# Chunk one-hots by source: two of four on ScalarE as one minus a clipped square, all four weighted on GpSimd

## The edit

VectorE makes the source one-hot of chunks 2 and 3 only. For chunks 0 and 1 ScalarE makes it in two steps: `apart`, the square of (source + 1 minus iota), and then Relu(1 - apart), which is 1 where the two are equal and 0 elsewhere, since both are whole numbers. The clip waits for the matmuls of the group that used the buffer before, and is queued behind the clearing of the accumulator. The scaling by the weight goes to GpSimd for all four chunks, in two instructions of two chunks. In the edge record, the source moves from bf16 column 6 to column 7, with column 6 zero, so that columns 6 and 7 read as one float32.

```diff
+        apart = at(CST + 17344, [128, 2, CG // 2, TT], F32, "apart")
...
-            def weighted(k):
-
-                act.wait_ge(ohd_ok, k + 1)
+            def apart_of(k):
+
                 for c in range(CG // 2):
-                    act.activation(mvt[:, k % 2, c, 0:TT + 1], ohd[:, k % 2, c, 0:TT + 1], ACT.Copy,
-                                   scale=rl_b[:, k * CG + c, 0:2].bitcast(F32)).then_inc(mva_ok, 1)
+                    act.activation(apart[:, k % 2, c, :], iota[:, :], ACT.Square, scale=-1.0,
+                                   bias=rl_b[:, k * CG + c, 6:8].bitcast(F32)).then_inc(apart_ok, 1)
+
+            def source_hot(k):
+
+                act.wait_ge(apart_ok, (k + 1) * CG // 2)
+                if k >= 2:
+                    act.wait_ge(ch_mm, k - 1)
+                act.activation(ohs[:, k % 2, 0:CG // 2, :], apart[:, k % 2, :, :], ACT.Relu, scale=-1.0,
+                               bias=ones[:, 0:1]).then_inc(ohsa_ok, 1)
...
                         if k == 0:
-                            weighted(0)
+                            act.wait_ge(adj_sum, 2)
+                            act.wait_ge(rl_in, 16)
+                            apart_of(0)
+                            source_hot(0)
                         if k + 1 < NGR:
-                            weighted(k + 1)
+                            apart_of(k + 1)
                         if 1 <= k < NGR - 1:
                             cleared(k - 1)
+                        if k + 1 < NGR:
+                            source_hot(k + 1)
...
                 pool.wait_ge(ohd_ok, k + 1)
-                nc.gpsimd.tensor_tensor(mvt[:, k % 2, 2:CG, 0:TT + 1], ohd[:, k % 2, 2:CG, 0:TT + 1],
-                                        rl_b[:, k * CG + 2:(k + 1) * CG, 0:2].bitcast(F32).broadcast_to([128, CG - 2, TT + 1]),
-                                        ALU.mult).then_inc(mvp_ok, 1)
+                for c in range(0, CG, 2):
+                    nc.gpsimd.tensor_tensor(mvt[:, k % 2, c:c + 2, 0:TT + 1], ohd[:, k % 2, c:c + 2, 0:TT + 1],
+                                            rl_b[:, k * CG + c:k * CG + c + 2, 0:2].bitcast(F32).broadcast_to([128, 2, TT + 1]),
+                                            ALU.mult).then_inc(mvp_ok, 1)
...
-            def one_hot(k, a, oh, done):
-
-                v.tensor_tensor(oh[:, k % 2, :, 0:TT], iota[:, None, :].broadcast_to([128, CG, TT]),
-                                rl_b[:, k * CG:(k + 1) * CG, a:a + 1].broadcast_to([128, CG, TT]),
+            def one_hot(k, a, oh, chunks, done):
+
+                m = chunks.stop - chunks.start
+                v.tensor_tensor(oh[:, k % 2, chunks, 0:TT], iota[:, None, :].broadcast_to([128, m, TT]),
+                                rl_b[:, k * CG + chunks.start:k * CG + chunks.stop, a:a + 1].broadcast_to([128, m, TT]),
                                 ALU.is_equal).then_inc(done, 1)
+
+            every, rest = slice(0, CG), slice(CG // 2, CG)
...
-                            one_hot(k + 2, 5, ohd, ohd_ok)
+                            one_hot(k + 2, 5, ohd, every, ohd_ok)
...
-                            one_hot(k + 2, 6, ohs, ohs_ok)
+                            one_hot(k + 2, 7, ohs, rest, ohs_ok)
...
-                pe.wait_ge(ohs_ok, k + 1)
                 for c in range(CG):
-                    if c < CG // 2:
-                        pe.wait_ge(mva_ok, k * CG // 2 + c + 1)
-                    else:
-                        pe.wait_ge(mvp_ok, k + 1)
+                    if c == 0:
+                        pe.wait_ge(ohsa_ok, k + 1)
+                    if c == CG // 2:
+                        pe.wait_ge(ohs_ok, k + 1)
+                    if c % 2 == 0:
+                        pe.wait_ge(mvp_ok, k * CG // 2 + c // 2 + 1)
```

More of the change, by code:

```diff
@@ L321, in build @@
         rec_w = sem("rec_w")
-        mva_ok = sem("mva_ok")
+        apart_ok = sem("apart_ok")
+        ohsa_ok = sem("ohsa_ok")
         mvp_ok = sem("mvp_ok")
@@ L728, in _ @@
             nc.gpsimd.tensor_copy(rec_b[:, :, 0:2].bitcast(F32), wc[:, :, None])
-            nc.gpsimd.memset(rec_b[:, :, 7:8], 0.0)
+            nc.gpsimd.memset(rec_b[:, :, 6:7], 0.0)
             steps.then(nc.gpsimd.tensor_copy(rec_b[:, :, 2], wc[:, :]))
@@ L822, in _ @@
                 floor_div(tc[:, a, :], ec[:, a, :], TT)
-                v.scalar_tensor_tensor(out=rec_b[:, :, 6 - a], in0=tc[:, a, :], scalar=-float(TT), in1=ec[:, a, :],
+                v.scalar_tensor_tensor(out=rec_b[:, :, 7 - 2 * a], in0=tc[:, a, :], scalar=-float(TT), in1=ec[:, a, :],
                                        op0=ALU.mult, op1=ALU.add)
@@ L832, in _ @@
             steps.then(v.tensor_copy(later[:, :, :], laterf[:, :, :]))
-            v.tensor_scalar(rec_b[:, :, 5:7], rec_b[:, :, 5:7], 1.0, None, ALU.add)
+            v.tensor_scalar(rec_b[:, :, 5::2], rec_b[:, :, 5::2], 1.0, None, ALU.add)
             def one_hot(b):
@@ L1041, in _ @@
             for k in range(2):
-                one_hot(k, 5, ohd, ohd_ok)
-                one_hot(k, 6, ohs, ohs_ok)
+                one_hot(k, 5, ohd, every, ohd_ok)
+                one_hot(k, 7, ohs, rest, ohs_ok)
             for n in range(2 * NT):
```

## The computation

```python
w_out = segment_sum(edge_w, src);  w_in = segment_sum(edge_w, dst)
c = edge_w * rsqrt(w_out[src] * w_in[dst])
deg_out = clip(segment_sum(ones, src), 1);  deg_in = clip(segment_sum(ones, dst), 1)
xs = x * rsqrt(deg_out)[:, None]
agg = segment_sum(xs[src] * c[:, None], dst) * rsqrt(deg_in)[:, None]
return relu(agg @ W + b)
```

## The kernel as it stood

| | before |
|---|---|
| time, median of three runs | 1572.92 us |
| profiled execution: time / span | 1572.4 us / 1570.6 us |
| TensorE busy (matmul / weight load) | 1377.6 us / 1146.9 us |
| VectorE busy | 946.2 us |
| GpSimd busy | 631.6 us |
| ScalarE busy | 459.9 us |
| source and destination matmuls of the groups, L1463 | 119.5 us in 832 |
| granted TensorE clock, mean | 0.948 |

### Its profile

The page is one execution under the profiler, slowest core; times in us unless marked ns, Lnnn a source line. Parts: engine busy times, 40 slices in busy tenths (PEclk is TensorE's granted clock), DMA queues, the critical chain, the costliest instruction groups (busy, mean ns, idle before and its releaser), DMA issues.

```text
span 1570.6 us, 23032 instructions
## 1 busy us (share of the span) xinstructions
PE 1377.6 (88%) x7624; PEld 1146.9 (73%) x7624; DVE 946.2 (60%) x1951; ACT 459.9 (29%) x969; POOL 631.6 (40%) x565
## 2 busy tenths in 40 slices
PE   1479989899989749999999999658999999999996
PEld 1357868787878537777777777437798798898894
DVE  7976655766455338899966545793635535526431
ACT  2112011212022225665642222302423334324320
POOL 3588888888887852222211111012123123122110
PEclk9999999999999969999999999558999999999998
DMA  4320221222022311020023333317458457456531
GB/s 140 80 69 4 55 61 28 35 73 56 3 56 36 81 43 35 15 60 15 2 60 115 128 104 117 121 29 202 142 160 231 144 146 237 145 168 213 146 96 35
DMA packets 68595, 144.69 MB, mean 92 GB/s; under 512 B 19196, under 2 KB 29604, under 8 KB 68517
## 3 DMA queue, kind: packets, MB, share of 16 engines
q1 hardware_dynamic: 43628, 103.51, 21.3%
q0 software_dynamic: 22896, 38.65, 11.5%
q10 hardware_dynamic: 1993, 1.51, 0.3%
HBM read 113.63 MB, written 32.26 MB: 93 GB/s over the span
## 4 chain that ended last, share of the span: by engine, by line
PE 53%; POOL 24%; issue 12%; DVE 9%; DMA 1%; ACT 1%; POOLq 1%; ACTq 0%; DVEq 0%
POOL rec_d L740 23%; PE P L1299 14%; PE P L1300 14%; PE P L1301 14%; PE P L1463 6%; PE P L1572 2%; PE P L1518 1%; PE P L1455 1%; DVE hits L1201 1%; DVE ohd L1027 1%; DVE adj L1055 1%; PE P L1511 1%; DVE ohs L1027 1%; DMA rows<-h_d,places_tok 0%; POOLq L740 0%
## 5 line engine op out<-in xcount | busy, mean ns | idle before, releaser
L740 POOL DMA_INDIRECT rec_d<-rec_b,place_e x320 | 410.4, 1282 | 133.3 <-issue 133.3
L1299 PE MATMUL P<-s_hi,xt_hi 128*125 128x512 f32 x480 | 204.3, 426 | 10.4 <-DVE s_lo L866 9.7
L1301 PE MATMUL P<-s_hi,xt_lo 128*125 128x512 f32 x480 | 191.5, 399 | 0.0
L1300 PE MATMUL P<-s_lo,xt_hi 128*125 128x512 f32 x480 | 190.9, 398 | 0.0
L1299 PE MATMUL P<-ex_hi,s_hi 128*128 128x392 f32 x512 | 176.3, 344 | 5.1 <-PE P L1301 5.1
L802 POOL DMA_INDIRECT out<-arow,places_tok x32 | 41.4, 1293 | 332.5 <-DVE arow L1273 323.6
L1300 PE MATMUL P<-ex_lo,s_hi 128*128 128x392 f32 x512 | 174.9, 342 | 0.0
L1301 PE MATMUL P<-ex_hi,s_lo 128*128 128x392 f32 x512 | 174.1, 340 | 0.0
L1262 DVE TENSOR_TENSOR gf<-sg,P 128x392 f32<-128x392 f32 x32 | 18.0, 563 | 200.0 <-ACT sg L673 200.0
L754 POOL TENSOR_TENSOR mvt<-ohd,rl_b 128x252 f32<-128x252 bf16 x104 | 64.0, 616 | 166.6 <-DVE ohd L1027 166.6
L1463 PE MATMUL P<-mvt,ohs 128*125 128x128 f32 x832 | 119.5, 287 | 3.3 <-issue 0.2
(11 more groups left out here) (261 smaller groups left out, 2780.7 us busy)
## 6 DMA issues: line engine op xcount, KB each, us to landing
raw<-wmain SPq DMA_DIRECT2D x32, 512.0 KB, 4.9
raw<-wpre SPq DMA_DIRECT2D x32, 512.0 KB, 5.6
raw<-wgate SPq DMA_DIRECT2D x32, 512.0 KB, 4.4
raw<-wpost SPq DMA_DIRECT2D x32, 512.0 KB, 4.8
rec_d<-rec_b,place_e POOLq DMA_INDIRECT x320, 2.6
attn_d<-sa SPq DMA_DIRECT2D x8, 625.0 KB
xin<-x SPq DMA_DIRECT2D x10, 448.0 KB
xt<-x SPq DMA_DIRECT2D x10, 448.0 KB
```

The lines of the kernel that those rows point to most:

```text
L740: pool.indirect_dma_start(out=rec_d, out_offset=bass.IndirectOffsetOnAxis(ap=place_e[:, k:k + 1], axis=0), in_=rec_b[:, k, :].bitcast(F32) ...
L1299: mm(out, lh, rh, start=first, stop=False)
L1300: mm(out, lh, rl_, start=False, stop=False)
L1301: return mm(out, ll, rh, start=False, stop=last)
```

## On the chip

Run time stayed within half a per cent, up by 0.48%.

| | before | after |
|---|---|---|
| time, median | 1572.43 us (4 runs, 1570.68 to 1576.09) | 1580.55 us (4 runs, 1578.49 to 1582.08) |
| ratio to before, 95% interval | | 1.0048 (1.0025 to 1.0070) |
| span of the profiled execution | 1570.6 us | 1576.8 us |
| wide matmuls of the groups, first to last start | 572.2 to 803.5, 231.3 us | 572.5 to 811.0, 238.5 us |
| VectorE busy, whole span | 946.2 us | 933.9 us |

The kernel became slower, by 8.1 us or half a per cent. The stretch of the groups alone is 7.2 us longer, which is as much as the whole span grew between the two profiled executions (6.2 us) and more: the loss is all in there. The rest of the program takes as long as before.

A forecast was written before the change was run, and what follows sets the result against it. The prediction took VectorE, nearly level with TensorE, to pace part of the groups' stretch; of 27 us less VectorE work at most 19 could return, about half lost, so 1572.9 minus 8 gives 1565 us, 8 in 10 between 1553 and 1577.

The forecast's parts named there:

- a second multiply, 616 ns, which fits into an idle time of 166.6 us: GpSimd, groups' stretch: the added multiply of 616 ns a group was to fit into its 166.6 us of idle time.
- VectorE paces part of the stretch: Groups' stretch, 572 to 806 us: VectorE's 1.83 us a group against TensorE's 1.77; slots without a group let it catch up.
- 27 us less work was given 8 us of gain: VectorE over 104 groups: 0.26 us less a group makes 27 us; at most 19 come back, the kernel gains 8.
- the sizes: ScalarE in the groups: two squares as wide as the 393 ns scalings, plus a 250-column clip of about 0.45 us a group.
- The loop was to grow by about 0.2 us: TensorE waits for the clip behind the accumulator's clearing: about 0.2 us more per two groups, four small matmuls hiding the rest.
- jitter and the new link: Groups' stretch: jitter and TensorE's new dependence on ScalarE were to keep about half of the at most 19 us.
- The way to slower that was named: Clearing and clip behind ScalarE's row-tile evacuations stall TensorE 0.6 us in 16 tiles: 1582 us; slower by over 0.3% had 0.17.
- The saving on the source one-hot: VectorE's source one-hot, 693 ns for 500 columns, halved: an estimated 0.26 us less a group.
- The ceiling of 19 us: Groups' stretch: TensorE's own work put near 215 us against a 234.0 us stretch, so at most some 19 us come back.

The follow-up runs named there:

- the two kernels with more GpSimd work: Kernel before plus a GpSimd multiply that nothing reads: 1588.64 us; kernel before with all four chunks scaled on GpSimd, none on ScalarE, source one-hots whole: 1588.12 us.

## Looking back

### Why the prediction was wrong

The forecast was 1565 us, 8 us faster; measured were 1580.55 us, 8 us slower, outside the range of 1553 to 1577.

**The main cause.** The second multiply on GpSimd holds up VectorE's one-hot by destination, the first step after each group's matmuls on the loop that paces TensorE. The cleanest test adds to the kernel before a multiply of the same shape that nothing reads, and leaves TensorE's program as it was: 1588.64 us, 14.0 us or 1.0089 of before. With the second multiply left out of the changed kernel, and with it TensorE's wait for it, the kernel took 1570.42 us, 0.9986 of before. Within the changed kernel VectorE's delay shows in three rows of the groups' stretch: the destination one-hots take 77.8 us in place of 70.1, the low parts from SBUF 9.0 in place of 6.1, the split of the weights 8.3 in place of 5.4, 13.5 us together.

How much of the changed kernel's loss this is, no run shows alone. With the multiply that nothing reads, the same three rows grew by 29.9 us for the 14.0 us lost; at that rate the 13.5 us here make some 6 us, as an estimate. A smaller part has another cause, which the prediction left out: TensorE has one wait more in each group, by estimate 2.7 us. Together that is about 9 us, and 9.4 us lie between the kernel before with nothing but its source one-hot halved (1571.10 us) and the changed kernel.

**The step that failed: "a second multiply, 616 ns, which fits into an idle time of 166.6 us".** The idle time was there; what the multiply needs was not free in it. Before the change, GpSimd's one multiply fell into the time of VectorE's add, which reads one input from the accumulator, and so met nothing: 609 ns was its median. A second one behind it reaches into VectorE's source one-hot, waits for that (a mean of 700 ns for the two), and then often runs into the next destination one-hot (47 times in 104 groups), which waits in its turn until the multiply has ended and takes 0.54 us more from there. The Trainium skill has this rule on the page "SBUF — State Buffer", section "Who interferes with whom": a VectorE instruction with two SBUF inputs and a GpSimd instruction that reads SBUF exclude each other for a whole instruction, and whichever starts first makes the other wait. The trace agrees: the low part from `yraw`, two SBUF inputs, has a mean of 1002 ns, and the one of the same width from the accumulator 679.

**"VectorE paces part of the stretch" failed too.** Start to start, VectorE's three instructions gave 1.83 us a group against TensorE's 1.77, so 27 us less work was given 8 us of gain. With the source one-hot halved and nothing else changed, the kernel took 1571.10 us, 0.9991 of before (0.9981 to 1.0000). The row that told it was quoted and misread: that VectorE waited only 22.8 us for the matmuls in all doesn't show that they waited for it. The destination one-hot starts under 0.12 us after the matmuls that free its buffer in 87 of 102 groups before the change, so VectorE was mostly on time; eight of the 15 late ones stand in a row, where VectorE also splits the weights. What paces most groups is a chain: matmuls, destination one-hot, add, clearing, next matmuls into the same accumulator. Its last link can be seen at TensorE, whose sequencer goes on 0.04 us after the clearing has ended in 66 of 102 groups before the change. The source one-hot comes after the add, beside the clearing, and making it shorter shortens nothing on the chain; 19 of the 27 us freed became idle time of VectorE.

**ScalarE: the sizes were about right, and the clip held nothing up.** The clip was put at 0.45 us and takes 0.501; the squares at 393 ns and take 387. The loop was to grow by about 0.2 us in two groups for the clip. It didn't: the clip had ended 0.30 us or more before the first wide matmul in every group, and with the clip ahead of the clearing the changed kernel stayed where it was, at 1581.22 us. That jitter and the new link would eat half of the gain is open, as there was next to no gain to eat. With ScalarE's new work but no second multiply the kernel took 1570.42 us, with neither 1571.10; the first has a TensorE wait less, so a cost of a few us isn't ruled out. The way to slower that was named, clearing and clip late behind the row tiles' evacuations, isn't the one by which it became slower: the clearing still starts within 0.06 us after the add's end in 86 of 102 groups (93 before).

**The saving on the source one-hot was right** (0.26 us forecast; 693 to 434 ns measured), and worth next to nothing.

**The ceiling of 19 us doesn't follow from its terms.** TensorE's own work was put near 215 us, from 1.77 us for a slot with a group and 0.76 us for one without. Those two give 104 x 1.77 + 20 x 0.76 = 199 us. Left out are the groups that begin with a load of addresses: before the change it takes a median of 2.81 us from the group ahead to such a group, and 2.02 us to another. No run's stretch was shorter than 228.6 us.

### What to carry to other kernels

Idle time of an engine is not room for more work until it is known what the other engines do in that time: here GpSimd had 166.6 us to spare, and 104 more multiplies of 0.61 us cost 14 to 15 us where little else changed (1588.64 against 1574.60 us, 1588.12 against 1572.84), because a running one shuts out VectorE instructions with two SBUF inputs. Place such work under VectorE instructions that read the accumulator, or on another engine, and look at which instruction comes next on VectorE: if that one heads a loop, the delay is paid again and again (29.9 us of VectorE's time in three rows, 14.0 us of the kernel's). Count what else moves with the work, too: here a wait more on TensorE in each group. And two engines that are nearly equally busy do not show which of them sets the pace; the test is whether the supposed bottleneck's instruction on the loop starts late when its input is ready, and here, in 87 of 102 groups, it didn't.

### What the runs showed of the hardware

The blocking between GpSimd and VectorE is by whole instructions, and its size is steady: a 500-column one-hot (two SBUF inputs) that meets a running multiply ends 0.53 to 0.54 us after it, in 47 cases of the changed kernel and in the two kernels with more GpSimd work alike. A multiply that meets a running 250-column one-hot takes 0.74 us (1.35 us for the pair, less 0.61), and one that meets a 500-column one-hot 1.04 us, in place of 0.61. One case shows both kinds of VectorE instruction under a running multiply (timeline of the changed kernel; the first GpSimd row is the second multiply of a pair):

```profile
719.76 0.79 POOL L769 TENSOR_TENSOR mvt<-ohd,rl_b 128x252 f32<-128x252 bf16 x1
720.00 1.09 DVE L1056 TENSOR_TENSOR y_lo<-yraw,y_hi 125x512 fp32r<-125x512 f32 x1
...
728.00 1.35 POOL L769 TENSOR_TENSOR mvt<-ohd,rl_b 128x252 f32<-128x252 bf16 x2 [0.62 <-DVE ohd L1043]
...
728.81 0.68 DVE L1054 TENSOR_TENSOR y_lo<-P,y_hi 125x512 fp32r<-125x512 f32 x1
```

The first low part starts while GpSimd works until 720.55 and ends at 721.09, 0.54 us later. The second, with one input from the accumulator, starts at 728.81 while GpSimd works until 729.35, and takes its 0.68 us all the same.

A wait that is an instruction of its own takes TensorE's sequencer 0.106 us, which shows as 0.40 us growing to 0.50 where the sequencer sets the pace.
